# Mixing stage of a four-layer network: the output projection in two parts, and another order of VectorE's work

**Profiler page.** How to read it: one execution, slowest core, us unless ns; L and a number is a source line. 1 busy time by engine, 2 the same in 40 slices (tenths; PEclk the granted TensorE clock), 3 DMA queues, 4 the chain that set the end, 5 groups by cost and what they waited for, 6 DMA issues and landing times. The chain is left out here.

```text
span 4913.8 us, 186274 instructions
## 1 busy us (share of the span) xinstructions
PE 3657.1 (74%) x74096; PEld 2658.1 (54%) x74097; DVE 2848.8 (58%) x8705; ACT 1640.1 (33%) x4452; POOL 1764.8 (36%) x2082
## 2 busy tenths in 40 slices
PE   6888888888888844777787777787865666766940
PEld 4655565556555632555555555555544555555840
DVE  5556655665566537565656555564335777775633
ACT  3433443344334421222222222222214555553210
POOL 2322332233223327443434344343113444442036
PEclk8888998899889975999889898989888999997975
DMA  2333333333333342545454545445442111112654
GB/s 76 113 123 112 100 113 123 112 100 113 123 112 100 112 144 75 146 139 149 136 158 128 157 130 158 128 141 149 137 108 58 45 43 43 43 44 70 189 161 146
DMA packets 686608, 559.84 MB, mean 114 GB/s; under 512 B 231680, under 2 KB 587136, under 8 KB 686464
## 3 DMA queue, kind: packets, MB, share of 16 engines
q1 hardware_dynamic: 674176, 524.76, 35.7%
q0 software_dynamic: 12288, 33.57, 2.1%
HBM read 295.47 MB, written 262.67 MB: 114 GB/s over the span
## 5 line engine op out<-in xcount | busy, mean ns | idle before, releaser
L534 PE MATMUL a_ps<-a_wqkvg,a_x1nT 128*128 128x512 f32 x1024 | 544.2, 693 | 0.0
L1476 ACT ACTIVATE c_uu<-c_ps 128x128 f32<-128x128 f32 x512 | 141.4, 276 | 936.4 <-PE c_ps L1259 936.4
L694 POOL TENSOR_TENSOR a_rnorm<-a_ss,minus_half 128x16 f32<-128x16 f32 x64 | 185.6, 2900 | 647.1 <-DVE a_ss L859 647.1
L1557 POOL TENSOR_TENSOR c_decay<-c_far,c_to_end 128x384 f32<-128x384 f32 (+2 forms) x192 | 150.2, 808 | 618.9 <-DVE c_q_mix L1660 543.3
L534 PEld LDWEIGHTS a_ps<-a_wqkvg,a_x1nT 128*128 128x128 f32 x1024 | 225.1, 226 | 269.3 <-issue 269.3
L1242 PE MATMUL c_ps<-c_uu,c_k_mix 32*32 32x64 f32 x12288 | 267.0, 239 | 62.8 <-ACT c_uu L1476 46.4
L635 ACT ACTIVATE a_tanh<-a_ps 128x512 f32<-128x512 f32 x256 | 152.2, 595 | 315.4 <-PE a_ps L534 315.4
L687 POOL TENSOR_TENSOR a_rstd<-a_var,minus_half 128x2 f32<-128x2 f32 x64 | 44.7, 698 | 589.8 <-DVE a_var L744 589.8
L1242 PEld LDWEIGHTS c_ps<-c_uu,c_k_mix 32*32 32x32 f32 x12288 | 175.8, 113 | 137.5 <-issue 137.4
L577 PE MATMUL a_ps<-a_pT,a_qk 128*128 128x256 f32 x1024 | 237.5, 385 | 0.0
L2098 ACT ACTIVATE d_probs<-d_probs,d_neg_max 128x128 f32<-128x128 f32 x512 | 198.5, 392 | 107.0 <-DVE d_neg_max L2201 107.0
(11 more groups left out here) (356 smaller groups left out, 9475.4 us busy)
## 6 DMA issues: line engine op xcount, KB each, us to landing
scratch_kqT<-a_kqT SPq DMA_DIRECT2D x128, 512.0 KB
c_kqT<-scratch_kqT SPq DMA_DIRECT2D x128, 512.0 KB, 4.1
scratch_vs<-a_vs SPq DMA_DIRECT2D x64, 512.0 KB
c_vs<-scratch_vs SPq DMA_DIRECT2D x128, 256.0 KB, 4.1
c_far<-scratch_reach SPq DMA_DIRECT2D x256, 96.0 KB, 2.7
e_tile_x<-scratch_sorted_x SPq DMA_DIRECT2D x160, 128.0 KB, 2.1
scratch_sorted_y<-e_tile_y SPq DMA_DIRECT2D x40, 512.0 KB, 3.0
scratch_gate<-a_gate SPq DMA_DIRECT2D x64, 256.0 KB
```

Source lines behind the costliest of these rows:

```text
L534: last = mm(ps[:, u, bank], x1nT[:, u, k], wqkvg[:, n, k], start=k == 0, stop=k == 1)
L694: chain.done(g.tensor_tensor(rnorm[:, u], ss[:, u], c["minus_half"][:, 0:2 * H], ALU.pow))
L1557: last = g.tensor_tensor(decay[:, :, :, at:at + n], far[:].rearrange("p t (g s) -> p t g s", g=HG)[:, :, :, at:at + n], near[:, :, :, k:k ...
```

**Timings so far.**

| what | value |
|---|---|
| time of the kernel, median of 3 | 4909.96 us (4905.57 to 4925.21) |
| profiled execution, its own time | 4915.96 us |
| its span in the profile | 4913.8 us |
| TensorE matmul busy (PE) | 3657.1 us, 74% |
| VectorE busy (DVE) | 2848.8 us, 58% |
| ScalarE busy (ACT) | 1640.1 us, 33% |
| GpSimd busy (POOL) | 1764.8 us, 36% |
| first remainder of the mixing stage to last residual addition | starts at 1920.9 us and 3668.1 us |
| one turn, 2800.37 to 2828.74 us | 28.37 us: PE 22.20, DVE 16.92, ACT 7.34, POOL 12.22 |
| granted TensorE clock in that turn | 0.87 |

**Task.**

```python
def step(S, x):
    qt, kt, vt, bt, gt = x
    S = S * jnp.exp(gt)[..., None, None]
    kv = jnp.einsum('bhk,ebhkv->ebhv', kt, S)
    delta = (vt[None] - kv) * bt[..., None]
    S = S + kt[None, :, :, :, None] * delta[..., None, :]
    ot = jnp.einsum('bhk,ebhkv->ebhv', qt * scale, S)
    return (S, ot)
...
core = jnp.einsum('ble,eblhv->blhv', w_full, o)
gate = _silu((h @ Wg).reshape(Bs, Ls, H, DV))
core = core * jax.lax.rsqrt(jnp.mean(core * core, axis=-1, keepdims=True) + 1e-05)
core = core * o_norm_weight * gate
return core.reshape(Bs, Ls, VDIM) @ Wo
...
x = x + _L0_ffn_ref(_layernorm(x, axis=-1), ...)
```

**Patch.** The four matmuls of `project` are split into two groups of two, which sum into two different PSUM banks. The first group stays where it was; the second stands behind the last solve of the turn. VectorE adds the input to the first sum (`residual`) and, at the end of the turn, the second sum to that (`residual_rest`). The store of the result and the load of the next `x1` move to the end of the turn on the DMA queue's engine; the loads of `perm` and `gate` wait for the gating instead. On VectorE the remainder of block 3 of tile 0 stands ahead of `rows1` and `take_off`, and `gated` ahead of `enter`.

```diff
 # semaphores
-        tail_in = count("tail_in", 3, 16)
+        tail_in = count("tail_in", 2, 16)
+        x1_in = count("x1_in", 1, 16)
-        out_ps = count("out_ps", 1)
+        out_ps = count("out_ps", 2)
+        x2_half = count("x2_half", 1)
 # DMA queue (SyncE)
-                    sp.dma_start(x1[:], dram["x1"][b]).then_inc(tail_in.sem, 16)
+                def load_residual(b):
+                    sp.dma_start(x1[:], dram["x1"][b]).then_inc(x1_in.sem, 16)
...
                     if before is not None:
-                        store(before)
+                        sp.wait_ge(y_ready.sem, y_ready.at(before, 1))
+                        hold(sp)
                         load_tail(it)
...
                         store_inverse(group(place, OUT))
+                    if before is not None:
+                        store(before)
+                        load_residual(it)
 # TensorE
-                def project(it):
-                    pe.wait_ge(yT_ready.sem, yT_ready.at(it, 1))
-                    for k in range(4):
-                        last = mm(ps[:, FILL, 0:D], yT[:, k], wo[:, k], start=k == 0, stop=k == 3)
+                def project(it, half):
+                    if half == 0:
+                        pe.wait_ge(yT_ready.sem, yT_ready.at(it, 1))
+                    for k in range(2 * half, 2 * half + 2):
+                        last = mm(ps[:, (FILL, 1)[half], 0:D], yT[:, k], wo[:, k], start=k == 2 * half, stop=k == 2 * half + 1)
                     last.then_inc(out_ps.sem, 1)
...
                     pull(it, 1, 2)
                     if before is not None:
-                        project(before)
+                        project(before, 0)
                     solve_rest(it, 1, 2)
                     pull(it, 1, 3)
                     if before is not None:
-                        pe.wait_ge(x2_ready.sem, x2_ready.at(before, 1))
+                        pe.wait_ge(x2_half.sem, x2_half.at(before, 1))
...
                     out_transposed(it, 0)
                     solve_rest(it, 1, 3)
+                    if before is not None:
+                        project(before, 1)
                     if following is not None:
                         pe.wait_ge(oT_sb[0].sem, oT_sb[0].at(it, 1))
                         products(following, 0)
 # VectorE
                 def residual(it):
                     dve.wait_ge(stored.sem, stored.at(it, 0))
+                    dve.wait_ge(x1_in.sem, x1_in.at(it, 1))
                     dve.wait_ge(out_ps.sem, out_ps.at(it, 1))
-                    v.tensor_tensor(x2[:], ps[:, FILL, 0:D], x1[:], ALU.add).then_inc(x2_ready.sem, 1)
+                    v.tensor_tensor(x2[:], ps[:, FILL, 0:D], x1[:], ALU.add).then_inc(x2_half.sem, 1)
+
+                def residual_rest(it):
+                    dve.wait_ge(x2_half.sem, x2_half.at(it, 1))
+                    dve.wait_ge(out_ps.sem, out_ps.at(it, 2))
+                    v.tensor_tensor(x2[:], ps[:, 1, 0:D], x2[:], ALU.add).then_inc(x2_ready.sem, 1)
...
                         scale_up(at, SET * now + 3)
+                    remainder(it, 0, 3)
                     if before is not None:
                         rows1(before)
                     if solving:
                         take_off(at, SET * now + 3)
-                    remainder(it, 0, 3)
...
                     remainder(it, 1, 1)
+                    if before is not None:
+                        gated(before)
                     if works(place, IN):
                         enter(it + IN, FILL + 2, part(place, IN), group(place, IN))
-                    if before is not None:
-                        gated(before)
...
                         take_off(later, SET * then + 1)
+                    if before is not None:
+                        residual_rest(before)
                     if following is not None:
                         keys_mixed(following, 0)
                         queries_mixed(following, 0)
```

**Effect.** New time over old: 0.9633, so faster.

The changed kernel took 4731.52 us (median of 4 runs, 4719.73 to 4756.73) against 4907.76 us before (4905.52 to 4925.21): a ratio of 0.9633, 95% interval 0.9589 to 0.9676, or 176 us less. The profiled execution of the changed kernel, 4719.73 us, is the quickest of its four, and that of the kernel before, 4915.96 us, lies 8 us above its median, so the two profiles are 196 us apart where the medians are 176 us apart.

The account below looks back on a forecast made before the run. TensorE was taken to pace the mixing stage, with gaps in one serial chain; 0.8 + 0.5 + 0.6 = 1.9 us per turn, times 63 turns 120 us, less a tenth to a fifth, gave 4808 us, between 4765 and 4865.

Parts of the forecast that it names:

- First step: Mixing stage: half 0's last remainder starts on VectorE near 2812.85 instead of 2814.21, saving TensorE 0.8 us per turn.
- Second step: Gating goes ahead of the 0.69 us entering of a new system, in 46 of 64 turns; 0.5 us per turn saved.
- Third step: Half the 3.38 us projection, 1.7 us, moves behind the last solve, where TensorE idles 0.61 us; gains 0.6 us per turn.
- The deduction for new waits: A tenth to a fifth taken off the 120 us sum for new short waits on VectorE, its order being tighter.
- The way to a slower end: Solve waits for VectorE, moved half costs 1.1 us each turn: 69 us more, 4979 us; chance of slower by over 0.5%: 0.03.

**Why the prediction was wrong.**

**The main cause of what was measured** is two things in about the ratio four to three: in the 44 turns of the mixing stage that still bring in new systems, TensorE's idle time fell by 96 us and its matmuls became 72 us shorter, because its granted clock was 0.97 instead of 0.90. The forecast had the first (1.9 us a turn, 84 us in 44 turns) and missed the second.

**The step that failed.** The forecast summed the idle time of TensorE that the change takes away, 1.9 us per turn, and took every matmul as long as it had been. In the profile before, the turn that gave the waits had a granted clock of 0.87. One-microsecond steps show where it went: TensorE was busy 0.46 and 0.09 of two microseconds while it waited for the gating, and then ran at 0.50 of its clock (1.2 GHz) for about three microseconds, through most of the projection; another such fall stands earlier in the turn. The projection's 3.38 us are 1.99 us where the clock is full. In the 44 turns, time at 1.2 GHz fell from 253 to 59 us, and 160 us of that were falls at the transposes that wait for the gating.

**Shown on the chip, not argued.** With the gating alone put back behind the entering of systems, the changed kernel took 4845 instead of 4732 us, 113 us more for a wait of 57.5 us. With four idle transposes, 0.66 us in all, put into that gap, and the gating as late as ever, it took 4766 us. So of the 113 us 79 are the clock and 34 the wait; up to 15 of the 79 may belong to the wait, because the filled kernel spent 28 us at 1.2 GHz where the changed one spent 59. Adding idle work to the gaps of the unchanged kernel made its 44 turns 54 us quicker (1204 to 1150 us), though nothing that TensorE waits for comes earlier in a turn; the whole kernel gained only 19 us, because later turns paid for the added work. The Trainium skill, page "TensorE: Matmul & The Clock Gate", section "A second HAM failure mode: psum-queue depth-cycling", tells of a kernel whose short, frequent idles between groups of matmuls let the clock swing between its two levels; these traces agree, with the clock of the 1-us steps going 1.00, 0.84, 0.50 and back to 0.96 within a turn.

**First step, the remainder ahead of other work: right.** Forecast 0.8 us per turn, 50 us in all; put back alone it cost 41 us (4772 against 4732 us). The clock had no part: 51 us at 1.2 GHz with the gap, 59 us without it. So in this kernel not every idle microsecond costs clock.

**Second step, the gating: right as a wait, wrong as a whole.** Forecast 0.5 us per turn, 32 us in all. With the clock held up by idle transposes, the late gating cost 34 us (up to some 50); with the clock left to fall, 113 us. A detail of the wait was missed too: the gating does not only start earlier, it is shorter. Behind the entering of systems (`enter`) it took 1.33 us, ahead of it 0.69 us. The Trainium skill, page "SBUF — State Buffer", section "SBUF: two separate sides", says that a VectorE operation with two inputs in SBUF and a GpSimd operation that reads SBUF lock a pair of ports against each other for a whole instruction. The trace of the kernel before agrees: a GpSimd multiply ran from 2822.23 for 1.08 us, the gating began at 2822.53 and ended 0.55 us after it. In the changed kernel the gating starts 0.39 us ahead of the GpSimd multiply and takes its 0.69 us, and the multiply takes 1.23 us.

**Third step, the projection in two parts: its worth depends on the others.** Forecast 0.6 us per turn, 38 us in all, by the wait of 0.61 us for the copied outputs. That wait, 26 us over the 44 turns, did vanish in the kernels that have the split. Yet alone the split gave nothing (4909.99 us, ratio 1.0008, 0.9993 to 1.0023), because with the gating's gap still there the time at 1.2 GHz rose from 253 to 386 us. On top of the two moves on VectorE it gave 53 us (4784 to 4732), and the time at 1.2 GHz fell from 133 to 59 us, although two groups of four matmuls take 2.26 us where eight in a row take 1.99. Here the terms shared a clock and did not add, and the forecast added them.

**The deduction for new waits** on VectorE, a tenth to a fifth or 12 to 24 us, was about right in size and wrong in kind. The one wait that grew notably is for ScalarE: the projection's wait for the copied y, from 16 to 32 us over the 44 turns. With the transposes earlier, ScalarE is still in another copy (of an inverse, 1.07 us from 2747.89) when they end at 2748.46, and starts the copy of y at 2748.74. TensorE has no wait for VectorE's new addition or the later store in the trace.

**The way to a slower end**, that the first half of the projection gives nothing back while the moved half costs its 1.1 us, did not come about in the changed kernel: in the turn shown the remainder was ready at 2749.61, and the first half of the projection ended only at 2750.58, so the solve behind it did not wait for VectorE.

**What stays open.** Why a gap of over 1 us before the remainder leaves the clock up and one of 1.39 us before the transposes of y does not, and why the split alone, with less idle time than before (218 against 253 us in the 44 turns), has more time at 1.2 GHz. The traces show that with the split the falls at the late gating are about as many but longer: 40 falls of 7.1 us on average against 38 of 4.4 us, and 35 of 8.3 us in the changed kernel with the gating put back. That the projection, cut in two, no longer makes one long row of matmuls behind the gap may be why, but no run tests it. Which feature of TensorE's work decides, the runs don't tell.

**What to carry to other kernels.**

Where TensorE paces a loop, put the granted clock of single microseconds beside its waits: a gap whose end is followed by 0.50 costs its own length and then up to half the speed of what comes behind, so closing it can be worth more than its idle time, and closing other gaps may be worth nothing until it is closed. A cheap test of such a gap is to put idle matmuls into it that nobody reads; with the gating late, 0.66 us of them per turn brought 79 us. Where there is no wait to hide them in they cost: 26 us in 17 turns of the kernel before. Where such a gap is found, give a price to the clock apart from the waits, and do not add the terms of several edits as if each had its own clock.

**What the runs showed of the hardware.**

Adding matmuls can shorten a kernel: with the gating late, 4845 us became 4766 us by four more transposes per turn. The eight matmuls of the projection in one row took 1.99 us at a granted clock of 1.00, and 3.38 us when they began at 0.50 and the clock rose before their end; in two groups they took 2.26 us (1.13 + 1.13) at 1.00 and 4.15 us (2.07 + 2.08) at 0.50. Small matmuls lose less: the 16 of a solve (32x64) took 0.34 us at 1.00 and 0.46 us at 0.50. An elementwise multiply on VectorE of two inputs in SBUF took 0.69 us, and 1.33 us when it began 0.30 us behind the start of a GpSimd multiply of 1.08 us.
